# Four residual graph layers on one core: a three-slot pipeline for the attention layer's projections and scores, and new seams between the stages

**Profile.** How to read it: one execution, slowest core, us unless ns; L and a number is a source line. 1 busy time by engine, 2 the same in 40 slices (tenths; PEclk the granted TensorE clock), 3 DMA queues, 4 the chain that set the end, 5 groups by cost and what they waited for, 6 DMA issues and landing times. The chain is left out here.

```text
span 791.6 us, 12008 instructions
## 1 busy us (share of the span) xinstructions
PE 746.7 (94%) x4361; PEld 621.7 (79%) x4361; DVE 574.8 (73%) x1447; ACT 474.8 (60%) x847; POOL 207.8 (26%) x259
## 2 busy tenths in 40 slices
PE   6999999999999999998996998999899999999994
PEld 6899978899998887664344887889788888888883
DVE  3899867767777788997577788699555656665655
ACT  1666677666775657787766776256655444444442
POOL 3344422221110052771002686133200101010100
PEclk9999999999999999999999999999999999999998
DMA  5222080000000000000000000000000000101001
GB/s 167 84 66 59 14 235 9 0 1 1 1 1 1 0 1 1 1 0 1 0 1 0 1 2 2 1 1 2 1 1 14 14 27 14 27 14 28 14 27 40
DMA packets 16778, 17.37 MB, mean 22 GB/s; under 512 B 1616, under 2 KB 11472, under 8 KB 16720
## 3 DMA queue, kind: packets, MB, share of 16 engines
q1 hardware_dynamic: 16720, 16.61, 7.2%
HBM read 12.41 MB, written 4.19 MB: 21 GB/s over the span
## 5 line engine op out<-in xcount | busy, mean ns | idle before, releaser
L759 ACT ACTIVATE gates<-ps,lbias 128x512 f32<-128x512 f32 (+1 forms) x252 | 147.6, 636 | 14.6 <-PE ps L112 11.2
L368 POOL TENSOR_TENSOR H<-hf,H 128x512 fp32r<-128x512 f32 (+1 forms) x36 | 50.1, 1391 | 177.8 <-DVE H L538 177.8
L110 PE MATMUL ps<-H,lstm 128*128 128x512 f32 (+1 forms) x252 | 94.3, 374 | 0.5 <-ACT gates L759 0.5
L112 PE MATMUL ps<-H,lstm 128*128 128x512 f32 (+1 forms) x252 | 92.7, 368 | 0.0
L111 PE MATMUL ps<-H,lstm 128*128 128x512 f32 (+1 forms) x252 | 92.6, 368 | 0.0
L750 ACT ACTIVATE tanc<-cell 128x512 f32<-128x512 f32 (+1 forms) x72 | 41.9, 582 | 68.0 <-DVE cell L601 56.7
L532 DVE TENSOR_TENSOR hf<-gates,tanc 128x512 f32<-128x512 f32 (+1 forms) x72 | 47.7, 663 | 38.5 <-ACT tanc L750 28.5
L124 ACT ACTIVATE f_h<-ps 128x512 fp32r<-128x512 f32 x64 | 38.3, 598 | 58.7 <-PE ps L112 58.7
L130 DVE SCALAR_TENSOR_TENSOR f_h<-ps,f_h 128x512 fp32r<-128x512 f32 x64 | 44.3, 692 | 33.0 <-ACT f_h L124 33.0
L110 PE MATMUL ps<-hs,lstm 128*128 128x512 f32 (+1 forms) x144 | 52.0, 361 | 2.5 <-DVE hs L541 2.5
L886 POOL TENSOR_SCALAR f_mv<-f_mv 128x4 f32<-128x4 f32 x15 | 3.4, 229 | 190.9 <-DVE f_mv L878 190.9
(11 more groups left out here) (249 smaller groups left out, 1992.9 us busy)
## 6 DMA issues: line engine op xcount, KB each, us to landing
fc<-in_xt SPq DMA_DIRECT2D x16, 256.0 KB, 2.7
out<-f_res SPq DMA_DIRECT2D x32, 128.0 KB, 1.9
lraw<-in_lstm_w SPq DMA_DIRECT2D x8, 256.0 KB, 3.0
late_raw<-in_late_w SPq DMA_DIRECT2D x8, 96.0 KB, 3.2
whole<-in_whole_w SPq DMA_DIRECT2D x1, 576.0 KB, 3.5
gnn<-in_gnn_w SPq DMA_DIRECT2D x1, 192.0 KB, 2.5
row_i<-in_src SPq DMA_DIRECT2D x1, 128.0 KB, 3.1
bg0b<-in_bg SPq DMA_DIRECT2D x1, 64.0 KB, 3.1
```

The lines of the kernel that those rows point to most:

```text
L110: nc.tensor.matmul(out, wh, xh, start=start, stop=False)
L112: return nc.tensor.matmul(out, wl, xh, start=False, stop=stop)
L368: nc.gpsimd.tensor_tensor(lo_, cols(c, hf[:, c.q, 0:c.n]), f32(hi_), ALU.subtract).then_inc(H_done, 1)
L759: nc.scalar.activation(gates[:, c.q, g, 0:c.n], ps[:, 4 * c.q + g, 0:c.n], ACT.Tanh if g == 2 else ACT.Sigmoid, bias=m.lbias[:, col:col + ...
```

**Old kernel.**

| | us |
|---|---|
| measured time, median | 793.62 |
| profiled execution: its own time | 793.36 |
| profiled execution: span | 791.6 |
| PE busy in the span | 746.7 (94%) |
| DVE busy | 574.8 (73%) |
| ACT busy | 474.8 (60%) |
| POOL busy | 207.8 (26%) |
| first stretch, 0 to 20 us: PE busy | 13.31 |
| L1's second product to the first slots of L2, 400 to 440 us: PE busy | 30.84 |
| last stretch, 780 to 792 us: PE busy | 2.92 |
| granted TensorE clock, share of full: whole execution / 400 to 440 / 780 to 792 | 0.993 / 0.96 / 0.67 |

**Task.**

```python
x = layernorm(x + L0(x, adj))      # two adj products with relu, then four skip lengths of LSTMs
x = layernorm(x + L1(x, adj))
x = layernorm(x + L2(x, adj))
x = layernorm(x + L3(x, adj))      # x is [64, 128, 128], adj [128, 128], float32

def L1(features, A):
    agg = einsum('nm,bmd->bnd', A_hat, features)
    h = relu(batchnorm(agg @ W1.T + b1))       # 128 -> 256, statistics over all 8192 rows
    return batchnorm(h @ W2.T + b2)            # 256 -> 128

def L2(H, A0):                                 # 4 heads of 32, 256 edges (src, dst)
    Xq, Xv = heads(H @ W_lin.T), heads(H @ W_val.T)
    e = einsum('behd,hd->beh', leaky_relu(Xq[:, src] + Xq[:, dst], 0.2), a) + log(A0[src, dst] + 1e-8)
    attn = segment_softmax(e, src)
    return segment_sum(attn * Xv[:, dst], src) @ W_out.T

def L3(x, adj):                                # weighting = adj * adj, widths 128, 256, 512, 128
    h = relu(weighting @ (x @ W1)); h = relu(weighting @ (h @ W2)); return weighting @ (h @ W3)
```

**Change tried.**

- Attention stage: the transpose is two slots behind, the product in the same slot, scoring three behind; FIRST goes from 19 to 17. The order of the work inside a slot changes on every engine. All norms but group 0's are on GpSimd; before, those of groups 1 and 3 were on ScalarE. The scaling of group i+1 is issued in slot i. Fillers of PE in the first slots change from 1, 1, 1, 1 to 0, 3, 1, 0.
- Start: two matmuls on a zeroed tile ahead of the first product, and the products of groups 0 and 1 issued together, into two banks.
- L1: in the first dense product the norms of groups 11, 13 and 15 leave VectorE (11 to ScalarE, 13 and 15 to GpSimd), group 4's add is issued earlier, and the logarithm and the square-root table move behind the last group. The second dense product is part of the front block.
- End: L3's third dense product waits for its input tile by tile; the last group's last product is one float32 matmul in place of a split and three; in the last slots VectorE writes the earlier group before it adds the last.

```diff
@@ -173,10 +173,10 @@
         with nc.sbuf_tensor("H", [128, 2, NG, T, GB], F32R, side="right") as m.H:
             at1 = -(-nc.sbuf_base // 32) * 32
             m.pre1 = pre1.enter_context(nc.sbuf_tensor("pre1", [128, 2, B, T], F32))
+            m.pre2, = over_pre2(nc, [("pre2_early", [128, B, T], F32)])
             front(nc, m, at0, at1, x, xt, adj, gnn_w, lstm_w, whole_w, late_w, vecs, bg0, bg1, src, dst)
-        with nc.sbuf_tensor("pre2", [128, B, T], F32, side="right") as m.pre2:
-            with pre1:
-                l1_second(nc, m)
+        with nc.sbuf_tensor("pre2", [128, B, T], F32, side="right"):
+            pre1.close()
             l2_l3(nc, m, out)
...
+        XW_BANK = (0, 4) + (0,) * (NG - 2)
...
+                    if g in l1.ON_POOL:
+                        l1.norm_p(pool, g)
...
+                vec.memset(warm[:, :], 0.0).then_inc(warmed, 1)
...
                         wait(v, prod[1], i)
-                        with_bias(xw, ps[:, 0, :], bg0b).then_inc(xw_ready, 1)
-
-                PREPARED, SHIFT = {(0, 1): 0, (1, 0): 1, (2, 0): 2, (3, 0): 3}, {(1, 0): 0, (1, 1): 1, (2, 1): 2}
+                        with_bias(xw, ps[:, XW_BANK[i], :], bg0b).then_inc(xw_ready, 1)
...
+                PREPARED, SHIFT = {(0, 1): 0, (2, 0): 2, (3, 0): 3}, {(1, 0): 0, (1, 1): 1, (2, 1): 2}
...
+                l1.add(v, l1.AHEAD)
                 state(last)
                 l1.shift(v, 3)
                 for k in range(l1.SLOTS):
                     l1.vector(v, k)
                 l1.coefs(v)
+                dense2.vector(v)
...
+                def x_product(i):
+                    pe.wait_ge(landed[i % 2], 16 * (i // 2 + 1))
+
+                    wait(pe, xw_ready, i if i > 1 else 0)
+                    mm_each(nc, ps[:, XW_BANK[i], :], xts[:, i % 2, :], w0).then_inc(prod[0], 1)
+
+                pe.wait_ge(warmed, 1)
+                for _ in range(2):
+                    nc.tensor.matmul(ps[:, 7, :], warm[:, 0:128], warm[:, :], start=True, stop=True)
+                pe.wait_ge(gnn_in, 16)
+                x_product(0)
+                x_product(1)
...
-                    if live(i, 0):
-                        if i == 0:
-                            pe.wait_ge(gnn_in, 16)
-                        pe.wait_ge(landed[i % 2], 16 * (i // 2 + 1))
-
-                        wait(pe, xw_ready, i)
-                        mm_each(nc, ps[:, 0, :], xts[:, i % 2, :], w0).then_inc(prod[0], 1)
+                    if live(i, 0) and i > 1:
+                        x_product(i)
...
                 keep_busy(nc, m, 7, 5)
+                dense2.tensor(pe)
...
-    ON_ACT = tuple(range(11)) + (12, 14)
+    ON_POOL = (13, 15)
+    ON_ACT = tuple(g for g in range(NG) if g not in ON_POOL)
...
-        if k == NG - 4:
+        if k == NG:
             nc.scalar.activation(m.loga[:, :], m.loga[:, :], ACT.Ln, bias=m.eps_log[:, 0:1]).then_inc(logged, 1)
+            nc.scalar.activation(early[:, :], m.eps_log[:, :], ACT.Sqrt).then_inc(early_root, 1)
...
-        if g < NG:
+        if r.AHEAD < g < NG:
             add(v, g)
-        n = k + 2
-        if ON_ACT[-2] - 1 <= n < NG and n not in ON_ACT:
-            v.wait_ge(ready, n + 1)
-            for b, x in enumerate(group4(X[:, n, :])):
-                b += n * GB
-                last = nc.vector.tensor_scalar(x, x, mv[:, b, 0:1], mv[:, b, 1:2], ALU.subtract, ALU.mult)
-            last.then_inc(normed_v, 1)
         if g < NG:
             count(v, g)
         if r.AHEAD <= g - 1 and g - 1 in ON_ACT:
...
+    def norm_p(pool, g):
+
+        x = X[:, g, :].rearrange("p (b d) -> p b d", b=GB)
+        mean, rstd = [mv[:, g * GB:(g + 1) * GB, k].unsqueeze(2).broadcast_to([128, GB, D]) for k in range(2)]
+        n = ON_POOL.index(g) + 1
+        pool.wait_ge(gathered, g + 1)
+        nc.gpsimd.tensor_tensor(x, x, mean, ALU.subtract).then_inc(centred, 1)
+        pool.wait_ge(centred, n)
+        pool.wait_ge(ready, g + 1)
+        nc.gpsimd.tensor_tensor(x, x, rstd, ALU.mult).then_inc(normed_p, 1)
...
-def l1_second(nc, m):
...
+def l1_second(nc, m, ctx, at, first):
...
+    def scalar(act):
+        act.wait_ge(first.chs, first.scaled_at)
+        for i in range(NG):
+
+            wait(act, prod, i - 1)
+            for t in range(2):
+                nc.scalar.activation(hid[:, i % 2, t, :], pre1[:, t, i, :], ACT.Relu, bias=m.bn1[:, 1, t:t + 1],
+                                     scale=m.bn1[:, 0, t:t + 1]).then_inc(relu, 1)
+        act.wait_ge(rec2, 1)
+        nc.scalar.activation(tmp[:, 4:5], tmp[:, 3:4], ACT.Sqrt).then_inc(root2, 1)
+
...
-                    if i == 2:
-
-                        nc.scalar.activation(tmp[:, 6:7], m.eps_log[:, :], ACT.Sqrt).then_inc(early_root, 1)
...
-        FIRST = NG + 3
-        SOFT = (NG // 2 + 6, NG + 6)
+        FIRST = NG + 1
+        SOFT = (NG // 2 + 3, NG + 3)
...
-        ON_ACT = (1, 3)
-
-        def on_act(g):
-
-            return len([n for n in ON_ACT if n < g])
-
-        def on_pool(g):
-
-            return g - 1 - on_act(g)
+        FILL = (0, 3, 1, 0)
...
@@ -1199,10 +1217,8 @@
                     if g == 0:
                         return
                     root_rows(nc, pool, mv, power, g, gathered, guarded, ready, behind=1)
-                    if g in ON_ACT:
-                        return
                     nc.gpsimd.tensor_tensor(x2, x2, mean, ALU.subtract).then_inc(centred, 1)
-                    pool.wait_ge(centred, on_pool(g + 1))
+                    pool.wait_ge(centred, g)
                     pool.wait_ge(ready, g)
                     nc.gpsimd.tensor_tensor(x2, x2, rstd, ALU.mult).then_inc(normed, 1)
...
-                    if live(i, 1):
-                        normalise(i - 1)
+                    if live(i, 0):
+                        normalise(i)
...
-                    if live(i, 6):
-
-                        pe.wait_ge(qvlo, 2 * (i - 6) + 2)
-
-                        wait(pe, leaked, i - 6)
-                        for b in range(GB):
-                            nc.tensor.matmul(sums[:, b, :], q[:, parity, HI, b, :], m.st[:, :], start=True, stop=False)
-                            last = nc.tensor.matmul(sums[:, b, :], q[:, parity, LO, b, :], m.st[:, :], start=False, stop=True)
-                        last.then_inc(summed, 1)
-                    if live(i, 3):
+                    if live(i, 2):
+                        g = i - 2
                         pe.wait_ge(normed_v, 1)
-                        wait(pe, normed, on_pool(i - 2))
-                        wait(pe, normed_a, on_act(i - 2))
-
-                        wait(pe, tlo, i - 3)
-                        for o, c in zip(group4(ps[:, 0, :]), group4(X[:, i - 3, :])):
+                        wait(pe, normed, g)
+
+                        wait(pe, tlo, g)
+                        for o, c in zip(group4(ps[:, 0, :]), group4(X[:, g, :])):
                             last = nc.tensor.transpose(o, c, m.ident[:, :])
                         last.then_inc(turned, 1)
-                    if live(i, 4):
-                        pe.wait_ge(tlo, i - 3)
-
-                        wait(pe, qvlo, 2 * (i - 4))
-                        for b, (h_, l_) in enumerate(zip(group4(xt[:, parity, HI, :]), group4(xt[:, parity, LO, :]))):
+                    if live(i, 0):
+                        pe.wait_ge(scaled, i + 1)
+
+                        wait(pe, added, i)
+                        for o, c in zip(group4(ps[:, 1, :]), group4(z[:, i % 2, :])):
+                            last = nc.tensor.transpose(o, c, m.ident[:, :])
+                        last.then_inc(back, 1)
+                        if i < len(FILL):
+                            keep_busy(nc, m, 7, FILL[i])
+                    if live(i, 3):
+                        g = i - 3
+                        pe.wait_ge(qvlo, 2 * g + 1)
+
+                        wait(pe, leaked, g)
+                        for b in range(GB):
+                            nc.tensor.matmul(sums[:, b, :], q[:, g % 2, HI, b, :], m.st[:, :], start=True, stop=False)
+                            last = nc.tensor.matmul(sums[:, b, :], q[:, g % 2, LO, b, :], m.st[:, :], start=False, stop=True)
+                        last.then_inc(summed, 1)
+                    if live(i, 2):
+                        g = i - 2
+                        pe.wait_ge(tlo, g + 1)
+
+                        wait(pe, qvlo, 2 * g)
+                        for b, (h_, l_) in enumerate(zip(group4(xt[:, g % 2, HI, :]), group4(xt[:, g % 2, LO, :]))):
                             last = mm3(nc, ps[:, 2 + b // 2, (b % 2) * 256:(b % 2) * 256 + 256], h_, l_,
                                        late(m, "QV", HI), late(m, "QV", LO), True, True)
                         last.then_inc(qv, 1)
-                    if live(i, 0):
-                        pe.wait_ge(scaled, i + 1)
-
-                        wait(pe, added, i)
-                        for o, c in zip(group4(ps[:, 1, :]), group4(z[:, parity, :])):
```

(185 more changed lines are left out.)

5 lines of the change are left out of this document (2 added, 3 removed).

**Forecast.** The kernel was taken as one long relay with PE busy nearly everywhere, so gains come from fill, drain and seams. Terms 2 + 1.2 + 2 + 1.5 + 2.5 = 9.2 us gave 784.5 us, range 779.5 to 790.

**After the run.** Change in run time: -1.1%.

The changed kernel takes 784.93 us (median of four runs, 784.38 to 786.08) against 793.66 us; the ratio is 0.9889, with a 95% interval of 0.9872 to 0.9906. That is 0.4 us from the predicted 784.5 us. The sum was right and two of its terms were not: the attention stage, which the prediction had 2 us faster, is 2.7 us slower (1.6 of them from a fallen clock), and L1's first product gives 5.7 us where 2 were expected.

The account below looks back on a forecast made before the run.

Parts of the forecast that it names:

- L1's first product: In L1's first dense product, norms off VectorE and the moved logarithm were guessed to gain 2 us.
- The attention slot: L2's steady slot grows from 4.26 to 4.85 us, as the transposed group's 0.68 us low part joins the VectorE loop.
- slots of 5.6 us: Attention-stage rival: GpSimd chain and softmax passes on VectorE lengthen slots, costing 12 us, giving 796 us; slower had chance 0.07.
- The attention stage as a whole: From first scaling to first weighing, 83.9 us becomes 17 slots, 82.5 us; some 2 us gained in all.
- The second product and the block boundary: Before attention, one block boundary goes, 0.5 us, and a 1.28 us table load leaves the second product: 1.2 us together.
- The start: At the kernel's start, a guessed gain of 1.5 us.
- The end: In the last group, tile-wise waits hide most of a 1.41 us wait and the last split's wait goes: 2.5 us.

**Why the prediction was right, and where it was not.**

The kernel was predicted at 784.5 us and took 784.93. The main cause of the 8.7 us is the work at the seams (the start, L1's first product, the boundary before the second, the end), about 11 us in all by the two traces. With the old six-slot stage put back and everything else as changed, the kernel took 782.6 us, where the kernel before took 794.98 beside it: 12.4 us from the seams alone (10.2 by the spans of the profiles, 791.6 and 781.4). The new layout of the attention stage, the change's main part, takes some of that away: 1.7 us by the spans of the two profiles (783.1 and 781.4), 2.3 by the medians, 3.7 by the ratios. The prediction's total was near by luck: two misses, of 4.7 and 3.7 us, had opposite signs.

- **The attention slot: right.** It was forecast to grow from 4.26 to 4.85 us, since a third low part would stand between two products of queries and values on VectorE. It measured 4.79 to 4.80 us. These rows of the changed kernel are one turn of that loop: high parts, three low parts, and the product straight behind the last.

```profile
426.44 0.60 ACT L124 ACTIVATE d_q<-ps 128x512 fp32r<-128x512 f32 x1
426.93 0.59 ACT L124 ACTIVATE V<-ps 128x512 fp32r<-128x512 f32 x1
427.56 0.69 DVE L131 TENSOR_TENSOR d_q<-ps,d_q 128x512 fp32r<-128x512 f32 x1 [0.99 <-ACT V L124]
428.17 0.68 DVE L131 TENSOR_TENSOR V<-ps,V 128x512 fp32r<-128x512 f32 x1
428.30 0.39 PE L1272 MATMUL ps<-st,d_q 128*128 128x256 f32 x1 [0.31 <-DVE d_q L131]
428.76 0.68 DVE L131 TENSOR_TENSOR d_xt<-ps,d_xt 128x512 fp32r<-128x512 f32 x1
429.50 0.38 PE L110 MATMUL ps<-late,d_xt 128*128 128x256 f32 x1
```

  What it did not see is a second loop of nearly the same length: the edge sums wait for the first low part (428.30) and the next product (429.50) stands behind them. With the third low part alone taken out of the loop the slot was still 4.73 us; with the sums behind the product as well it was 4.36. GpSimd's norms, by which the prediction feared slots of 5.6 us, were all in that kernel too, so they did not bound the slot. The Trainium skill says in "TensorE: Matmul & The Clock Gate", section "Step-by-step: what each phase is for", that the matmuls themselves stay in program order and only weight loads are pulled ahead. The trace agrees: in the kernel with only the third low part taken out, the product's banks had been read out by 435.03 us, and the product began at 435.54, straight behind the last edge sum.

- **The attention stage as a whole: wrong.** The step said that 17 slots of 4.85 us, 82.5 us, are shorter than the 83.9 us from first scaling to first weighing, and gain 2 us in all; its own two figures give 1.4. Measured: 85.4 us, and 8.8 us more to the first added output (7.3 before). Three things were left out. The softmax passes now fall into slots in which VectorE is already full: two slots took 5.71 and 6.13 us. In the first VectorE waited 1.29 us for the exponential, which stands behind the product's high parts on ScalarE; in the second it had two of the softmax's passes ahead of the low part of q, by its timeline:

```profile
475.31 0.66 DVE L1420 TENSOR_TENSOR_SCAN s_top<-same,s_run 128x256 f32<-128x256 f32 x1
476.08 1.75 DVE L1423 RECIPROCAL s_top<-s_top 128x256 f32<-128x256 f32 x1
477.75 0.63 DVE L131 TENSOR_TENSOR d_q<-ps,d_q 128x512 fp32r<-128x512 f32 x1
```

  Before, the same two passes came when adds and statistics of the stage were over. Second, the granted clock fell to half in the first slots, 1.7 us on six fillers. Two kernels with the same stage whose clock stayed up there, with L1's norms or its adds put back, took 148.9 us from the first scaling to L3's first low part; the changed kernel took 150.5, the kernel before 147.8. So 1.6 of the 2.7 us go with the clock and 1.1 with the layout. With the old stage put back the clock fell too, and the way took 149.0 us. Third, the last group's own work now overlaps the first weighings (its low part of q came at 492.61 us, behind the first weighing at 491.41; before, at 496.90, ahead of 498.02), so a start two slots sooner is not a first output two slots sooner. From the stage's parts: the first group's q is there 3.2 us sooner (4 were forecast), the sixteen groups take 7.1 us more (67.5 to 74.6), the way from the last q to the first output is 0.9 shorter and that to L3 another 0.3: 2.7 us lost.

- **L1's first product: right in kind, sized at 2 us, measured 5.7 us with the adds ahead of it.** Up to the coefficients of L1's first batch norm the lead grows by 1.4 and then 4.3 us. With the norms of groups 11, 13 and 15 back on VectorE, the way from the adds of the first slots to the coefficients took 2.5 us more. With the logarithm back in the middle it took 3.5 us more, 1.8 up to ScalarE's next copy and 1.7 behind it, where the clock had fallen. 2.5 and 1.8 make up the 4.3. Moving two groups' adds and statistics, which the prediction left out, is the 1.4, of which 0.3 were paid ahead of it in the LSTM's last turn. The prediction had a guess there where rows were to be had: VectorE's timeline of the kernel before shows slots of 4.8 and 4 us with these norms, among slots of 3.16.

- **The second product and the block boundary: right**, 1.2 us forecast and 1.2 measured: 0.5 from the coefficients to the first relu (0.69 us before, 0.19 after), 0.7 from there to the first scaling, with one table load fewer. **The start: right**, 1.5 and 1.5 at the first high part of L0's output (16.31 and 14.78 us), though no row stood behind the forecast.

- **The end: right in kind, 2.5 us forecast, 3.0 measured.** The last group's product no longer waits (1.7 us), the single matmul gives 0.9, and writing the earlier group first gives 0.5, which the sum did not have. The end of the changed kernel, VectorE's timeline:

```profile
778.65 0.38 DVE L898 BATCH_NORM_AGGREGATE f_mv<-f_stats 128x2 f32<-128x6 f32 x4
779.40 0.18 DVE L1678 RECIPROCAL f_mv<-f_mv 128x4 f32<-128x4 f32 x1 [0.37 <-ACT f_mv L1666]
779.61 1.12 DVE L1684 TENSOR_SCALAR f_res<-X,f_mv 128x128 f32<-128x128 f32 x4
```

  From the start of the statistics' aggregation to the last norm it is 0.96 us; before it was 1.5, since another group's 1.09 us of norms stood between.

What stays open: a stage with the short loop and the softmax passes outside full slots was not tried. The start, the boundary and the end's three parts were not undone one by one; their sizes are read from the two traces, and that each change made its part is argued from the lines and not shown by a run.

**What to carry to other kernels.**

Before counting the slots that a shallower pipeline saves, write out the loop between two uses of the same buffer, in each engine's program order, and every pass that newly falls inside it: here three slots less of depth cost 0.53 us in every slot and more than the fill gave back. Work that is in no loop (a table load, a few norms, the last split) gave 0.7 to 2.5 us apiece here when it left a stretch in which the other engines wait for it. Judge a move of 1 us by an event in the trace right behind it, and not by the kernel's time, which the clock further down can give back.

**What the runs showed of the hardware.**

TensorE's granted clock fell by half for a few microseconds, and not at the same place in all kernels: between 409 and 413 us of the changed kernel; between 412 and 416 with the old stage in it, and again around 431; between 436 and 439 in the kernel before; after 363 with the logarithm back, and again around 413 and 485; around 481 with the third low part out of the loop, around 419 and 477 with the sums moved as well; and nowhere before the last stretch with the norms or the adds back. In the changed kernel TensorE had 0.66 us of work in the 2 us before 408, and 1.63 in the next 2. With the norms back it also had 0.66 us of work in 2 us, from 408 to 410, and the clock stayed at full; what decides between the two is not shown. The two levels are 1.2 and 2.4 GHz. Six fillers that took 2.74 us at the upper one took 4.44 where the clock had fallen, and delayed the transposes behind them by 1.7 us. The Trainium skill says in "TensorE: Matmul & The Clock Gate", section "What's actually happening", that the clock's throttle is binary. The rows of the changed kernel agree: from 400 to 416 us, in stretches of one to four microseconds, the granted clock was 0.50 or 1.00 of full, and between them only where it changed (0.78 and 0.74 on either side of 0.50).
